# One order of pieces for another on all five engines of a pipelined feed-forward and scan kernel

### What is the reference?

```python
def fp4_linear(x, w):                      # both quantised blockwise (16) to the E2M1 grid
    return jnp.einsum('bsk,nk->bsn', fp4_quant_dequant(x), fp4_quant_dequant(w))

def ffn(x, w_gate, w_up, w_down):          # hidden width 704
    h = silu(fp4_linear(x, w_gate)) * fp4_linear(x, w_up)
    return fp4_linear(h, w_down)

def scan(x, ...):                          # N = 16 states per channel
    BC = x @ W_in + b_in
    dt = softplus((x @ W_dt1 + b_dt1) @ W_dt2 + b_dt2)
    tmp = A * dt[..., None]
    h = associative_scan over time of (exp(tmp), expm1(tmp) / tmp * dt * B * x)
    return sum(h * C, axis=-1) + D * x

x = x + 0.5 * ffn(layernorm(x), ...)
x = x + scan(layernorm(x), ...)
x = x + 0.5 * ffn(layernorm(x), ...)
```

### What was edited?

All five lists are replaced by lists with the same pieces in another order. The pieces themselves, their waits, the buffers and the code are the same. The new order was made by replaying measured durations under the kernel's own semaphores.

```diff
@@ -26,38 +26,38 @@
 
 ORDER = {
     "PE": """
-    S.c0 S.k0 S.k1 A.gu0 S.w0 S.w1 S.e0 S.e1 S.w2 A.gu1 A.gu2 S.w3 S.c1 S.p0 S.p1 S.w4 S.w5 A.gu3 S.w6 S.w7 S.p2
-    S.c2 A.gu4 A.gu5 S.c3 S.w8 S.p3 S.p4 S.w9 A.gu6 S.p5 S.c4 S.p6 A.gu7 C.gu0 S.w10 S.w11 S.p7 S.c5 S.p8 S.p9
-    S.w12 C.gu1 A.dn0 S.w13 C.gu2 S.c6 S.w14 S.w15 C.gu3 S.p10 A.dn1 C.gu4 S.w16 S.w17 S.p11 A.dn2 S.p12 C.gu5
-    S.c7 A.dn3 S.c8 S.p13 C.gu6 S.w18 C.gu7 S.c9 S.p14 S.w19 S.w20 S.p15 S.p16 S.p17 C.dn0 S.w21 S.w22 C.dn1
-    S.w23 S.c10 R.xt0 S.w24 S.w25 R.rb0 S.c11 S.p18 S.p19 R.bt0 S.p20 S.w26 S.c12 S.p21 S.w27 S.p22 S.p23 R.z0
-    S.w28 S.w29 S.c13 C.dn2 S.w30 S.c14 S.p24 S.p25 S.p26 S.p27 S.w31 S.c15 S.p28 C.dn3 S.p29 S.p30 S.p31
+    S.c0 S.k0 S.k1 A.gu0 S.w0 S.w1 S.e0 S.w2 S.w3 S.e1 A.gu1 A.gu2 S.c1 S.p0 S.w4 S.p1 S.w5 A.gu3 S.w6 S.w7 S.c2
+    A.gu4 A.gu5 S.w8 S.w9 S.c3 S.p2 S.p3 S.p4 S.w10 A.gu6 S.c4 A.gu7 S.p5 C.gu0 S.p6 S.p7 S.w11 S.p8 C.gu1 S.c5 S.p9
+    S.w12 A.dn0 S.w13 S.c6 S.p10 C.gu2 S.w14 S.w15 C.gu3 S.p11 A.dn1 S.c7 C.gu4 A.dn2 S.w16 C.gu5 S.w17 C.gu6 A.dn3
+    S.w18 C.gu7 S.c8 S.p12 S.p13 S.w19 S.p14 S.w20 S.p15 S.p16 S.c9 C.dn0 S.p17 S.p18 S.w21 S.w22 S.c10 C.dn1 S.c11
+    S.w23 R.xt0 S.p19 S.w24 S.w25 R.rb0 S.p20 S.p21 S.c12 S.p22 S.p23 R.bt0 S.w26 S.w27 R.z0 S.w28 S.p24 S.c13 C.dn2
+    S.w29 S.c14 S.p25 S.w30 S.p26 S.p27 S.w31 S.c15 S.p28 C.dn3 S.p29 S.p30 S.p31
     """,
     "DVE": """
-    S.k0 S.k1 S.g0 S.g1 S.p0 A.hid0 S.p1 C.xa0 C.xa1 A.hid1 C.xs0 A.am0 S.g2 A.hid2 S.g3 S.p2 S.g4 S.p3 C.xm0
-    S.g5 C.xm1 S.g6 A.hid3 A.am1 A.qs0 A.hid4 S.p4 S.p5 S.g7 A.hid5 C.qy0 C.qy1 A.qm0 A.qm1 S.p6 S.p7 S.g8 S.g9
-    A.hid6 S.p8 S.p9 A.hid7 A.am2 A.am3 A.qs1 A.qv0 S.g10 S.g11 C.hid0 S.p10 S.p11 A.qm2 A.qm3 S.g12 A.qv1
-    C.hid1 S.g13 C.am0 A.res0 A.qv2 C.hid2 S.p12 S.g14 S.g15 C.hid3 C.am1 A.res1 S.p13 C.qs0 A.qv3 S.g16 S.g17
-    C.qm0 C.hid4 A.res2 C.qm1 C.hid5 S.p14 S.p15 C.am2 C.qv0 A.res3 C.hid6 S.p16 S.p17 S.g18 C.hid7 C.qv1 C.am3
-    C.qs1 S.g19 S.g20 C.res0 S.p18 S.p19 C.qm2 S.g21 S.g22 C.res1 S.g23 S.p20 S.p21 S.g24 S.g25 N.xa0 N.xa1
-    S.p22 S.p23 R.tb0 N.xs0 C.qm3 C.qv2 R.sc0 R.cb0 S.p24 S.g26 S.g27 S.p25 S.g28 S.p26 S.p27 C.qv3 N.xm0 N.xm1
-    C.res2 S.g29 S.p28 S.p29 S.g30 S.g31 N.qy0 S.p30 S.p31 C.res3 R.dt0 N.qy1 S.y0
+    S.k0 S.k1 S.g0 S.g1 S.p0 S.p1 A.hid0 S.g2 C.xa0 C.xa1 A.hid1 C.xs0 S.g3 A.am0 A.hid2 S.g4 S.p2 C.xm0 S.g5 S.p3
+    C.xm1 A.hid3 S.g6 A.am1 S.p4 A.qs0 A.hid4 S.g7 S.p5 C.qy0 S.g8 A.hid5 A.qm0 A.qm1 S.p6 S.p7 S.g9 A.hid6 C.qy1
+    A.qv0 A.hid7 A.am2 A.am3 S.p8 A.qs1 C.hid0 S.p9 S.g10 S.g11 S.p10 A.qm2 S.p11 S.g12 A.qv1 C.hid1 S.g13 S.p12
+    A.qm3 A.res0 C.hid2 A.qv2 C.am0 S.p13 C.hid3 S.g14 C.am1 A.res1 C.qs0 A.qv3 S.g15 S.p14 C.hid4 C.qm0 S.p15
+    A.res2 C.qm1 C.hid5 S.g16 S.g17 C.am2 C.qv0 C.hid6 A.res3 S.g18 C.qv1 C.hid7 S.p16 C.am3 S.p17 C.qs1 S.g19 S.p18
+    S.g20 C.qm2 C.res0 S.p19 S.g21 S.p20 S.p21 S.g22 C.res1 S.g23 S.p22 S.p23 S.g24 N.xa0 N.xa1 C.qm3 C.qv2 N.xs0
+    S.g25 R.sc0 R.cb0 R.tb0 S.g26 S.p24 S.p25 S.g27 S.g28 S.p26 N.xm0 N.xm1 S.p27 C.qv3 C.res2 S.g29 S.p28 S.p29
+    S.g30 N.qy0 S.g31 S.p30 S.p31 C.res3 N.qy1 R.dt0 S.y0
     """,
     "ACT": """
-    S.b0 S.b1 S.b2 S.d0 S.d1 C.sq0 S.d2 A.gu0 C.ln0 A.gu1 A.gu2 S.d3 S.b3 S.d4 S.d5 S.d6 C.ax0 C.ax1 S.d7 S.d8
-    A.gu3 A.gu4 S.b4 S.b5 A.gu5 A.ah0 A.sh0 A.ah1 S.d9 S.d10 A.gu6 A.gu7 S.b6 S.b7 C.gu0 A.sh1 S.d11 S.d12 S.d13
-    S.d14 A.ah2 A.ah3 S.d15 C.gu1 C.gu2 S.b8 C.gu3 S.d16 S.d17 S.d18 C.sh0 S.d19 C.gu4 C.ah0 S.b9 C.ah1 C.gu5
-    S.b10 S.b11 S.b12 C.gu6 R.sq0 C.gu7 S.d20 S.d21 S.d22 N.sm0 S.d23 C.ah2 R.ln0 N.sq0 S.d24 S.d25 C.sh1 R.xt0
-    N.ln0 S.b13 R.rb0 S.d26 C.ah3 S.d27 R.ch0 S.b14 S.b15 S.d28 S.d29 S.d30 N.ax0 N.ax1 S.d31 R.z0 R.xh0
+    S.b0 S.b1 S.b2 S.b3 S.d0 S.d1 S.d2 C.sq0 S.d3 A.gu0 C.ln0 A.gu1 S.b4 A.gu2 S.d4 S.d5 C.ax0 S.d6 S.d7 C.ax1 A.gu3
+    S.b5 A.gu4 S.b6 A.gu5 A.sh0 S.d8 S.d9 S.d10 A.ah0 A.ah1 A.gu6 A.gu7 S.b7 C.gu0 S.d11 S.b8 A.sh1 S.d12 S.d13
+    S.d14 A.ah2 A.ah3 C.gu1 S.b9 S.b10 C.gu2 C.gu3 S.d15 S.d16 S.d17 S.d18 C.gu4 C.sh0 C.ah0 C.ah1 C.gu5 S.b11 C.gu6
+    S.d19 S.d20 S.d21 C.gu7 R.sq0 S.d22 C.sh1 N.sm0 C.ah2 R.ln0 S.d23 S.d24 N.sq0 S.b12 R.xt0 N.ln0 C.ah3 S.b13
+    S.d25 R.rb0 R.ch0 S.d26 S.d27 S.b14 S.d28 S.d29 S.d30 S.b15 R.xh0 N.ax0 N.ax1 S.d31 R.z0
     """,
     "POOL": """
-    S.bl0 C.mn0 S.bl1 S.bl2 C.ln0 S.bl3 S.bl4 S.bl5 C.xv0 C.xv1 S.bl6 C.mx0 S.bl7 C.mx1 A.mv0 A.mv1 A.sl0 A.mh0
-    A.mh1 A.qp0 A.sl1 A.mv2 A.mv3 A.qp1 A.mh2 A.mh3 A.qp2 S.bl8 S.bl9 A.qp3 C.sl0 C.mv0 C.mv1 C.mh0 C.mh1 R.mn0
-    S.bl10 C.qp0 C.qp1 R.ln0 S.bl11 C.mv2 N.mn0 S.bl12 S.bl13 C.mh2 N.ln0 C.sl1 S.bl14 S.bl15 C.mv3 C.qp2 C.mh3
-    N.xv0 N.xv1 C.qp3 N.mx0 N.mx1 R.xl0
+    S.bl0 S.bl1 S.bl2 S.bl3 C.mn0 C.ln0 S.bl4 C.xv0 C.xv1 S.bl5 C.mx0 S.bl6 S.bl7 C.mx1 A.mv0 A.mv1 A.sl0 S.bl8
+    A.mh0 A.mh1 A.qp0 A.qp1 A.mv2 A.mv3 A.sl1 A.mh2 A.qp2 A.mh3 A.qp3 S.bl9 S.bl10 C.mv0 C.mv1 C.sl0 C.mh0 C.mh1
+    R.mn0 C.qp0 S.bl11 C.qp1 R.ln0 C.mv2 S.bl12 S.bl13 S.bl14 N.mn0 C.mv3 N.ln0 C.mh2 S.bl15 C.sl1 N.xv0 C.qp2 C.mh3
+    N.xv1 C.qp3 N.mx0 N.mx1 R.xl0
     """,
     "SP": """
-    S.keep0 C.tx0 C.tx1 A.ht0 A.ht1 A.ht2 A.ht3 N.load0 C.ht0 C.ht1 C.ht2 C.ht3 N.tx0 N.tx1 C.store0
+    C.tx0 C.tx1 S.keep0 A.ht0 A.ht1 A.ht2 A.ht3 N.load0 C.ht0 C.ht1 C.ht2 C.ht3 N.tx0 C.store0 N.tx1
     """,
 }
```

### What did one profiled run look like?

One profiled execution on the slowest core, in us unless ns is written; L12 is line 12 of the kernel. 1 busy time (PEld: TensorE's weight loads), 2 busy tenths in 40 slices (PEclk: granted clock), 3 DMA queues, 4 the chain that ended last, 5 costly groups with the idle time before them and its releaser, 6 DMA issues. The chain is left out here.

```text
span 3706.0 us, 79630 instructions
## 1 busy us (share of the span) xinstructions
PE 3274.1 (88%) x28716; PEld 2342.0 (63%) x28716; DVE 3390.0 (91%) x5419; ACT 2998.1 (81%) x6314; POOL 2873.9 (78%) x2489
## 2 busy tenths in 40 slices
PE   0589999999999999999999999999999999999984
PEld 0266666666666666666666666666666666666663
DVE  5499999999999999999999999999999999999984
ACT  1388888888888988888888888888888888888872
POOL 2458878888878878887888888878888888888854
PEclk9799999999999999999999999999999999999997
DMA  2112322222222222222222223222322222232212
GB/s 37 26 32 50 61 48 55 54 64 48 54 58 51 55 54 64 42 60 49 51 57 61 50 52 64 50 49 56 64 43 60 54 53 54 57 64 45 51 35 43
DMA packets 583023, 192.07 MB, mean 52 GB/s; under 512 B 544039, under 2 KB 578280, under 8 KB 582632
## 3 DMA queue, kind: packets, MB, share of 16 engines
q1 hardware_dynamic: 582632, 186.98, 24.6%
HBM read 19.16 MB, written 16.78 MB: 10 GB/s over the span
## 5 line engine op out<-in xcount | busy, mean ns | idle before, releaser
L788 DVE TENSOR_TENSOR_SCAN state<-w_ps,decay 128x512 f32<-128x512 f32 x1024 | 1208.8, 1205 | 51.7 <-PE w_ps L1311 50.0
L1237 PE MATMUL gu_ps<-wgu,qxT 128*128 128x352 f16 x6144 | 1025.0, 318 | 104.2 <-ACT gate L1056 55.5
L1311 PE MATMUL w_ps<-bdif,x_parts 128*128 128x129 f16 (+1 forms) x12288 | 846.0, 221 | 97.1 <-DVE state L788 89.2
L1311 PEld LDWEIGHTS w_ps<-bdif,x_parts 128*128 128x128 f16 x12288 | 749.5, 98 | 219.6 <-issue 175.0
L1237 PEld LDWEIGHTS gu_ps<-wgu,qxT 128*128 128x128 f16 x6144 | 574.1, 99 | 476.8 <-ACT gate L1056 70.7
L1123 ACT ACTIVATE decay<-dt,A_sb 128x512 f32<-128x512 f32 x1024 | 686.2, 711 | 62.9 <-DVE state L788 45.6
L798 DVE SCALAR_TENSOR_TENSOR c_state<-state,inv_A,rep_ps 128x512 f32<-128x512 f32 x1024 | 720.9, 734 | 6.6 <-issue 2.6
L495 POOL TENSOR_TENSOR bdif<-dif,B_lo 128x516 f16<-128x516 f16 x512 | 534.7, 1058 | 158.8 <-PE w_ps L1311 158.4
L1251 PE MATMUL dn_ps<-wd,qhT 128*128 128x256 f16 (+1 forms) x4608 | 588.9, 278 | 65.9 <-DMA qhT<-qh 64.4
L1331 PE MATMUL y_ps<-ident,c_state 128*128 128x128 f32 x4352 | 621.4, 279 | 14.5 <-DVE c_state L798 14.4
L1111 ACT ACTIVATE bdif<-dif,B_tok 128x129 f16<-128x129 f16 x2048 | 628.9, 393 | 0.0
(11 more groups left out here) (161 smaller groups left out, 3786.0 us busy)
## 6 DMA issues: line engine op xcount, KB each, us to landing
x_in<-in_L_attn_x SPq DMA_DIRECT2D x32, 512.0 KB, 3.8
x_s<-x_a SPq DMA_DIRECT2D x32, 512.0 KB, 3.8
out<-x_out SPq DMA_DIRECT2D x32, 512.0 KB, 3.2
qhT<-qh SPq DMA_TRANSPOSE x256, 3.7
qxT<-qx SPq DMA_TRANSPOSE x128, 3.1
hid<-in_L_ffn_w_gate SPq DMA_DIRECT2D x1, 704.0 KB
bdif<-in_L_ffn_w_up SPq DMA_DIRECT2D x1, 704.0 KB
val<-in_L_ffn_w_down SPq DMA_DIRECT2D x1, 704.0 KB, 13.1
```

Source lines behind the costliest of these rows:

```text
L788: v.tensor_tensor_scan(state[:, n % 2, gi, :], w_ps[:, gi, :], decay[:, n % 2, gi, :], 0.0, ALU.add, ALU.mult).then_inc(state_ready.sem, 1)
L1237: last = te.matmul(gu_ps[:, m, 0:FH], qxT[:, t // 2, 4 * (t % 2) + xp * G + c], wgu[:, c, wp, a:a + FH], start=begin, stop=end)
L1311: last = te.matmul(w_ps[:, gi, t * P:t * P + wide], x_parts[:, seq % 2, xp, t, gi * P:(gi + 1) * P], bdif[:, n % NB, t, bp, 0:wide], start ...
```

### How fast was the old version?

| | before |
|---|---|
| time, median of 3 | 3732.95 us (3718.72 to 3735.81) |
| span of the profiled execution | 3706.0 us |
| TensorE busy | 3274.1 us (88%) |
| VectorE busy | 3390.0 us (91%) |
| ScalarE busy | 2998.1 us (81%) |
| GpSimd busy | 2873.9 us (78%) |
| DMA, mean | 52 GB/s |

### Faster or slower?

The edit cost 8.0% of the run time.

The kernel after takes 4026.16 us (median of 4 runs, 4023.66 to 4031.83) against 3729.95 us before: a ratio of 1.080, with a 95% interval of 1.076 to 1.084. The change costs about 8%. All runs named here are fast ones, except the two experiments of a single execution, whose state is not known.

A forecast was written before the change was run, and what follows sets the result against it. VectorE, busy through most of each period, was taken to bound the kernel: 1.5 us of waits saved, less 0.5 for dt and 0.1 for silu, net 0.9, 31 times, giving 3705 us, 8 in 10 between 3640 and 3780.

The forecast's parts named there:

- all that a better order can give back, since no instruction goes away: VectorE's waits for w_ps, gu_ps, dn_ps, gate and magic: 4.6 us a period, a ceiling of 143 us over 31 periods.
- the sum: Waits saved less the costs for dt and silu: net 0.9 us a period, 31 times, 28 us less, about 3705 us.
- the strongest slower case: C.gu7's silu holds VectorE 1.5 us a period at hid7, first scan 0.7, only 1.0 of waits saved: about 3770 us.
- A third of the waits gone: VectorE's waits for other engines: the new lists remove a third, 1.5 us a period.
- dt behind N.qy1: N.qy1 ahead of R.dt0 frees A.gu0's bank about 0.7 us later, before the first scan; charged 0.5 us a period.
- Six silu visits instead of five: ScalarE switches from exponentials to silu once more a period: 2.6 us more ScalarE work, charged 0.1 us on the critical path.

The follow-up runs named there:

- the two experiments of a single execution: Kernel before with GpSimd's list alone in the new order: 3936.81 us; kernel after with GpSimd's list as before: 4161.24 us.

### Why was the prediction wrong?

The forecast was 3705 us, a little faster; the kernel took 4026 us.

**The main cause.** VectorE bounds this kernel, and the new order makes its elementwise instructions between SBUF tiles meet GpSimd's, by which they are held: the instruction waits, inside its own duration, until GpSimd's is through. So the engines do not meet only at semaphores. Over the execution VectorE is busy 307.6 us more with the same instructions, of a loss of 316.1 us in span. Four groups carry most of it: qx and qh (the quantised inputs of the projections, tensor_tensor products) and magic and x_magic (tensor_scalar). They take 25.0 us a period after and 15.5 before, of the 10.7 us by which the period grew. With these four replaced by reductions of about the same undisturbed length, the new order took 3641.4 us and the old one 3645.0: the difference of 8% was 0.1%. With GpSimd's list alone put in the new order the kernel took 3936.8 us, two thirds of the loss.

**The step that failed.** The prediction took every instruction's length from the profile before and held it fixed: "all that a better order can give back, since no instruction goes away" counts waits alone, and so did both the sum and the strongest slower case (3770 us). A change of length was put at nothing without a reason; it measured 9.6 us a period for the four groups and 1.0 for a cast. The lengths were themselves a product of the order. In the order of before 502 of 812 instructions of the four groups (62%) start while GpSimd runs nothing; in the new order 231 of 742 (31%) do. A qx product that lasts 0.41 us in an idle stretch of GpSimd takes 1.74 in its new place, a qh product of 0.83 takes 2.20, and a cast of 64 columns takes 1.23 us instead of 0.20. The table of groups before already held the sign: the qh product's mean was 923 ns where single rows showed 0.83, and among the qx rows of 0.42 us stood this one:

```profile
2124.91 2.13 DVE L691 TENSOR_TENSOR qx<-x_grid,x_scale_hi 128x512 f16<-128x512 f16 x1
```

The replay that made the new order, from measured durations, is open to the same fault; how it treated them was not seen here.

**A third of the waits gone.** Forecast: 1.5 of 4.6 us a period. The waits for gu_ps and gate did go, and dn_ps fell from 27.9 to 4.1 us, but the wait for w_ps rose from 41.7 to 125.2. All waits went from 4.8 to 5.4 us a period. With the four groups as reductions, the new order waits 2.6 us a period and the old one 4.4, so there the forecast gain of waits exists. A cast (1.23 us instead of 0.20) and a scale (463 ns instead of 288, four times a period) that are still held in the new order take 1.7 of these 1.8 us back, and 3.6 us over the whole execution are left.

**dt behind N.qy1.** The prediction said that the first scan of a period, behind dt, waits longer because two qx products (N.qy1) now run ahead of dt, and put 0.5 us a period for it. The wait right before that scan grew by 1.8 us, from 1.4 on average to 3.2. But where the four groups are reductions it is 0.7 us in the old order and 0.6 in the new, so the move of N.qy1 costs nothing measurable there; the growth has another cause, which the next paragraph tells. The rest of the rise in w_ps, 1.6 us a period, lies at other scans and is the same with the reductions; it belongs to the new order.

**TensorE's clock.** Its mean granted clock between 300 and 3450 us fell from 0.99 to 0.93, between its levels of 1.2 and 2.4 GHz, as TensorE waited more (136.9 us for hid alone, where it was 13.0). Where the fall meets the first scan, it costs time. Three periods of the kernel before, from the end of dt to the first scan, whose waits are 0.50, 1.75 and 3.34 us, and one of the kernel after, with 3.30 (start:end us, length, busy us of PE, PEld, DVE, ACT and POOL, granted clock, DMA share, GB/s):

```profile
1149.79:1153.53 3.74, 3.47 (x31) 2.07 (x30) 3.24 (x13) 3.48 (x8) 1.61 (x3) 1.00 0.52 123
2021.62:2026.60 4.98, 4.98 (x31) 2.74 (x30) 3.23 (x12) 4.72 (x12) 2.53 (x5) 0.66 0.66 188
2131.86:2138.44 6.58, 6.58 (x31) 3.35 (x30) 3.24 (x13) 5.18 (x12) 3.76 (x7) 0.51 0.65 200
...
2667.91:2673.78 5.87, 5.87 (x31) 2.81 (x31) 2.57 (x10) 5.81 (x14) 1.62 (x4) 0.60 0.24 47
```

Before, the clock is full throughout this stretch in 17 of 29 periods, and the wait is 0.5 us; in the other 12 it falls to the lower level for a part, and the wait is 1.7 us in six of them and over 3 in the other six. After, it falls in all 26, and the wait is 3.2 on average. With the reductions it stays full in 28 of 29 periods of the new order, with a wait of 0.5. What TensorE did before the fall shows in its waits for c_state, before and after:

```profile
PE y_ps L1331 <- DVE c_state L798: 12.3, 6, 2.2
PE y_ps L1331 <- DVE c_state L798: 50.6, 26, 2.1
```

A pair of held qx products (N.qy0, 1.88 and 1.27 us) keeps VectorE from the c_state that TensorE needs, just ahead of dt: in 6 periods before, the six with a wait of over 3 us, and in all 26 after. So the held products starve TensorE, its clock falls behind that, and the first scan waits for both: 1.8 us a period more than before, about 56 us over 31 periods by this estimate, which the waits saved elsewhere hide. In the six periods with 1.7 us no product was held at this place; there the fall alone goes with 1.2 us more, and what brought it on is not shown. What the lower clock costs in other places was not separated.

**Six silu visits instead of five.** The prediction charged 0.1 us a period for one more switch of ScalarE from exponentials to silu. The count was right: 160 silu table loads in 26.4 periods. The price was not there. VectorE's waits for gate went from 15.0 us to none in the stretch, and they are none with the reductions too.

### What carries over to other kernels?

Where GpSimd and VectorE both work on SBUF, an instruction's length belongs to the order that it was measured in. Before replaying or re-sorting lists, split each VectorE group by what GpSimd was doing at its start, and give the undisturbed length plus the rest of GpSimd's instruction to those that can be held. Moving a single piece can cost: a GpSimd piece of 1.05 us put into an idle stretch of GpSimd made the kernel 0.85% slower, most of it through meetings later in the period, and two qx products of VectorE moved out of such a stretch made it 1.3% slower. If the busy time of an engine grows while its instruction count stays, look at means per group before looking at waits.

### What did the runs show of the hardware?

- A short instruction can lose most. A cast of 64 columns took 195 ns before and 1233 after; with the new order on all engines but GpSimd, three scale instructions of 64 columns, which took 130 to 225 ns before, took 589 to 834 ns on average. They are held for the rest of a GpSimd instruction, whatever their own size.
- A tensor_reduce over 704 16-bit columns took 865 ns beside the same GpSimd work beside which a tensor_tensor over the same 704 columns took 1330 ns on average and 827 at its shortest. The scan and the product with rep_ps, which each have an operand in PSUM, kept their length too (1205 to 1210 and 734 to 731 ns). One SBUF operand alone is not enough: magic, a tensor_scalar, went from 407 to 602 ns. With reductions in place of four groups this kernel was 2.3% faster in its old order, though they do not compute the same values.
- The hold is charged to the instruction's own duration. The profile shows it neither as idle time nor in the list of waits: the qh group has 0.0 us of idle time before it in both kernels.
- A held instruction ends a fixed time after GpSimd's: 0.28 us for a qx product, 0.75 for qh, 0.20 for magic, in 475 of the 511 cases after. Where GpSimd starts only 0.02 to 0.03 us earlier by the profile, it is GpSimd that is held (2.28 us for a grid, where the mean is 1.69).
- In the kernel before, the wait ahead of the first scan of a period was 0.5 us where TensorE's granted clock was 1.00 from dt on, and 1.7 us where it was 0.66, with the same instructions at the same lengths on VectorE. A wait of about 2.1 us of TensorE just before went with a clock of 0.50 to 0.55 and a wait of over 3 us.
